# Rotary queries and keys made already turned, with VectorE's shuffle for the partners

### Which function is being tuned?

```python
q = (layernorm(x) @ Wq).reshape(B, T, 16, 64)     # two halves of 32 for each head
k = (layernorm(x) @ Wk).reshape(B, T, 4, 64)
v = (layernorm(x) @ Wv).reshape(B, T, 4, 64)
q1, q2, k1, k2 = rope(q1), rope(q2), rope(k1), rope(k2)   # o1 = x1*cos - x2*sin; o2 = x1*sin + x2*cos
diff = softmax(q1 @ k1.T * scale + mask) - lam * softmax(q2 @ k2.T * scale + mask)
out = groupnorm(diff @ v) * (1 - LAMBDA_INIT) @ Wo
```

### What was edited?

Queries and keys are projected with their columns on partitions, so that they come out already turned, in five blocks of two units by 256 tokens (`rp0` to `rp3` for queries, `rp4` for keys). A rotary partner now lies 16 partitions away, and VectorE's `stream_shuffle` brings it there. The row's factor lies along the free axis: it goes out to DRAM and comes back broadcast, and GpSimd multiplies the cosine and sine tables by it, once a round. GpSimd multiplies a query's shuffled partner by the sine and adds into `qT`; VectorE does both multiplications of the keys. Values get products of their own, `v0` in slot 2 and `v1` at the round's end. The context scores `x3` move from slot 5 to slot 6, and the group means from the ring of products to that of transposes. The input loads are reordered, the weights' centring in the first round uses PSUM banks of its own, and the load of the first experts' weights waits for the rotation's adds.

```diff
-    sums = [..., ["qa0", "qb0"], ["kv0"] + ["qx0", "qx1"], ["qa1"] + ["x0", "x1"], ["qb1"] + ["x2", "x3"],
-            ["kv1"], ["vx1"], ["h0"], ["gmean"] + ["h1"]]
+    sums = [..., ["v0", "rp4"], ["rp0"] + ["qx0", "qx1"], ["rp1"] + ["x0", "x1"], ["rp2"] + ["x2"],
+            ["rp3"] + ["x3"], ["vx1"], ["h0"], ["v1"] + ["h1"]]
-    turns[UNITS - 1] += ["pT2", "pT3"] * s3 + ["kT", "qT0"] * s1
-    turns[UNITS] += ["qT1", "qT2"] * s1
+    turns[UNITS - 1] += ["pT2", "pT3"] * s3
 # SyncE
+            if 1 in rd.stages:
+                sp.wait_ge(rooted[0], TT * (r + 2))
...
+                sp.dma_start(factors[0, :].rearrange("(t p) -> p t", p=P), rstd[:, 0:TT], ...).then_inc(factors_out, 16)
+                sp.wait_ge(factors_out, 16 * (r + 2))
+                sp.dma_start(rbc[:, :], factors.broadcast_to([P, T])).then_inc(factors_in, 16)
 # GpSimd
+            def rope(m):
+                emptied(pool, sums, f"rp{m}")
+                if m < 4:
+                    a, b, to = rope1[:, m % 2, :, :], rope2[:, m % 2, :, :], qT[:, 2 * m:2 * m + 2, :]
+                    nc.gpsimd.tensor_tensor(b, b, sinr[:, :].unsqueeze(1).broadcast_to([P, 2, T]), ALU.mult).then_inc(sine_in, 1)
...
+                else:
+                    a, b, to = rope_k[:, 0, :, :], rope_k[:, 1, :, :], kT[:, :, :]
+                if s2:
+                    pool.wait_ge(head_full[1], (r * UNITS + (2 * m + 2 if m < 4 else UNITS)) * 2)
+                nc.gpsimd.tensor_tensor(to, a, b, ALU.add).then_inc(rope_sum, 1)
+            def tables():
+                pool.wait_ge(factors_in, 16 * (r + 2))
+                nc.gpsimd.tensor_tensor(cosr[:, :], tab[:, COS:COS + T], rbc[:, :], ALU.mult)
+                nc.gpsimd.tensor_tensor(sinr[:, :], tab[:, SIN:SIN + T], rbc[:, :], ALU.mult).then_inc(tabled, 1)
...
             for s in range(2, UNITS):
                 if s2:
                     shares(s)
                 if s1:
-                    for k in {2: [0, 1], 3: [2], 4: [3], 5: [4], 6: [5]}.get(s, []):
+                    if s == 2:
+                        tables()
+                    for k in {3: [0], 4: [1], 5: [2], 6: [4], 7: [3]}.get(s, []):
                         rope(k)
 # ScalarE
-            weights(2, 3)
+            weights(2)
             unit(6)
+            weights(3)
...
-                halves(turns, "kT", kT[:, :, :])
-                halves(turns, "qT0", qT[:, 0:2, :])
...
 # VectorE
+            def rope(m):
+                if m == 4:
+                    dve.wait_ge(tabled, r + 2)
...
+                src, cos = ps.rearrange("p (u t) -> p u t", u=2), cosr[:, :].unsqueeze(1).broadcast_to([P, 2, T])
+                if m == 4:
+                    sin = sinr[:, :].unsqueeze(1).broadcast_to([P, 2, T])
+                    vec.stream_shuffle(rope_k[:, 1, :, :], src, OTHER)
+                    vec.scalar_tensor_tensor(out=rope_k[:, 0, :, :], in0=src, scalar=-SCALE, ..., in1=cos).then_inc(k_shuffled, 1)
...
+                    vec.scalar_tensor_tensor(out=rope_k[:, 1, :, :], in0=rope_k[:, 1, :, :], scalar=-SCALE, ..., in1=sin).then_inc(freed, 1)
+                else:
+                    vec.stream_shuffle(rope2[:, m % 2, :, :], src, OTHER)
+                    vec.tensor_tensor(rope1[:, m % 2, :, :], src, cos, ALU.mult).then_inc(freed, 1)
...
             if s1:
-                rope(0)
-                rope(1)
+                rope(4)
             unit(3)
             if s1:
-                rope(2)
+                rope(0)
...
-            lowest_context(2, 3)
+            lowest_context(2)
...
             unit(6)
+            lowest_context(3)
             if s3 and not last:
                 normal_weights(0)
             if s3:
                 normal_weights(1)
             if s1:
-                rope(5)
+                rope(3)
             unit(7)
 # TensorE
+            def value(t):
+                product(f"v{t}", [[(xT[:, c, t * P:(t + 1) * P], wqkv_sb[:, c, 0:KV * HD]) for c in range(KC)]], KV * HD)
+            def rotary(b):
+                at = (KV * HD if b == 4 else BANK + 2 * P * b)
+                product(f"rp{b}", [[(wqkv_sb[:, c, at + u * P:at + (u + 1) * P], xT[:, c, :]) for c in range(KC)]
+                                   for u in range(2)], T)
...
             if s1:
-                qkv(0, 0)
+                value(0)
             late(2)
             if s1:
-                qkv(0, 1)
+                rotary(4)
             visit(3)
             collect(1)
             if s1:
-                qkv(0, 2)
+                rotary(0)
...
             collect(6)
-            if s1:
-                pe.wait_ge(rope_sum, (r + 2) * (3 * TT))
-                turn("kT", [qk[:, t, (UNITS + g) * P:(UNITS + g + 1) * P] for g in range(2) for t in range(TT)])
-                turn_queries(0)
...
                 scores([(0, 0)])
-                turn_queries(1)
             collect(7)
             if s1:
-                turn_queries(2)
-                turn_queries(3)
+                value(1)
```

More of the change, by code:

```diff
@@ L24 @@
 NQKV = NQK + KV * HD
-ROPE_PARTS = [(0, 512), (512, 512), (1024, 256)]
+BLOCKS = 5
+OTHER = [d ^ DH // 2 for d in range(DH)]
 BANK = 512
@@ L96, in turn_names @@
     last = s3 and not s1 and not s2
[L97 to L100, removed]
+    turns = [["rT0", "rT1"] * s4, [], ["keyT"] * s4, [], [], [], [], ["pT0", "pT1"] * s3, [], ["gmean"] * s2]
+    sums = [["gvar", "kx0", "kx1", "vx0"] * s3, ["route0", "route1"] * s4 + ["wo0", "wo1"] * s3, ["v0", "rp4"] * s1,
+            ["rp0"] * s1 + ["qx0", "qx1"] * s3, ["rp1"] * s1 + ["x0", "x1"] * s3, ["rp2"] * s1 + ["x2"] * s3,
+            ["rp3"] * s1 + ["x3"] * s3, ["vx1"] * s3, ["h0"] * s3, ["v1"] * s1 + ["h1"] * s3]
     if stages == (1, 2):
         sums[0] = ["cpw", "cmw"]
-    if stages == (1,):
-        sums[0] = ["cp0", "cp1", "cm0", "cp2", "cm1", "cm2"]
     if last:
@@ L162, in at, with build @@
         return self.nc.alloc_sbuf_tensor_at(name, shape, FP32, offset=self.base + offset)
-def build(nc, x, xturn, ctx, wqkv, wo, wx, wr, cols, tabs, wexp, out, table, toks):
+def build(nc, x, xturn, ctx, wqkv, wo, wx, wr, cols, tabs, wexp, out, table, toks, factors):
     with ExitStack() as stack:
@@ L175, in build @@
         with ExitStack() as st:
[L176 removed]
+            attention(nc, st, psum, place, x, xturn, ctx, wqkv, wo, wx, wr, cols, tabs, wexp, out, table, factors, found, tab, w_slot, w_in)
         with ExitStack() as st:
@@ L192, in alone, with attention @@
     eng.nop(nofuse=True)
-def attention(nc, st, psum, place, x, xturn, ctx, wqkv, wo, wx, wr, cols, tabs, wexp, out, table, found, tab, w_slot, w_in):
+def attention(nc, st, psum, place, x, xturn, ctx, wqkv, wo, wx, wr, cols, tabs, wexp, out, table, factors, found, tab, w_slot, w_in):
     def sb(name, shape, dt=FP32):
@@ L200, in sem @@
         return st.enter_context(nc.semaphore(name))
-    slab = {name: place.at(name, shape, AT[name]) for name, shape in SLAB_PLAN if name not in ("pad", "spare")}
+    slab = {name: place.at(name, shape, AT[name]) for name, shape in SLAB_PLAN if name not in ("pad", "spare", "gap")}
     wqkv_sb, wo_sb, wx_sb = slab["wqkv_sb"], slab["wo_sb"], slab["wx_sb"]
@@ L216, in attention @@
     xt, ct, xn2, xT, part_sum = (slab[n] for n in ("xt", "ct", "xn2", "xT", "part"))
-    rope1, rope2, qk, qT, kT = (slab[n] for n in ("rope1", "rope2", "qk", "qT", "kT"))
+    rope1, rope2, rope_k, qT, kT = (slab[n] for n in ("rope1", "rope2", "rope_k", "qT", "kT"))
+    rbc, cosr, sinr = (slab[n] for n in ("rbc", "cosr", "sinr"))
     v, v_next, ex, diff, diffT = (slab[n] for n in ("v", "v_next", "ex", "diff", "diffT"))
@@ L241, in attention @@
     averager = sem("averager")
+    chunks_in, part_in, mean_in, centred = sem("chunks_in"), sem("part_in"), sem("mean_in"), sem("centred")
     full = {n: sem(f"bank{n}_full") for n in range(4, 8)}
@@ L246, in attention @@
                                               for n in ("measured", "stats", "ve_in", "rooted", "normed"))
-    k_roped, rope_sum = sem("k_roped"), sem("rope_sum")
+    rope_sum, tabled = sem("rope_sum"), sem("tabled")
+    factors_out, factors_in = sem("factors_out"), sem("factors_in")
+    sine_in, k_shuffled = sem("sine_in"), sem("k_shuffled")
     v_in = sem("v_in")
@@ L304, in rows_of, with projection @@
             return a[bass.ds(i * T, T), :].rearrange("(t p) d -> p t d", p=P)
-        sp.dma_start(xt[:, :, :], rows_of(x, 0)).then_inc(x_in, 16)
+        def projection(n):
+            s = slice(n * BANK, (n + 1) * BANK)
+            sp.dma_start(wqkv_sb[:, :, s], wqkv[:, :, s]).then_inc(wqkv_in[n], 16)
+        projection(0)
         sp.dma_start(tab[:, :], tabs).then_inc(consts_in, 16)
         sp.dma_start(col[:, :], cols).then_inc(consts_in, 16)
[L309 to L313, removed]
+        projection(1)
+        sp.dma_start(xT[:, :, :], xturn[0]).then_inc(xT_in, 16)
+        projection(2)
+        sp.dma_start(xt[:, :, :], rows_of(x, 0)).then_inc(x_in, 16)
```

(185 more changed lines are left out.)

51 lines of the change are left out of this document (7 added, 44 removed).

### Where does the old version spend its time?

How to read it: one execution, slowest core, us unless ns; L and a number is a source line. 1 busy time by engine, 2 the same in 40 slices (tenths; PEclk the granted TensorE clock), 3 DMA queues, 4 the chain that set the end, 5 groups by cost and what they waited for, 6 DMA issues and landing times. The chain is left out here.

```text
span 1821.7 us, 31003 instructions
## 1 busy us (share of the span) xinstructions
PE 1695.4 (93%) x9322; PEld 869.0 (48%) x9322; DVE 1292.4 (71%) x3638; ACT 856.6 (47%) x3014; POOL 702.7 (39%) x905
## 2 busy tenths in 40 slices
PE   6789999999999999999999999999999988489996
PEld 2444545455555555555555555555555444233332
DVE  4476787877777777778787878787878673665553
ACT  0464645455555555546464645464646451123221
POOL 2344444444444434343444444443434331124432
PEclk9789999999999999999999999999999989789998
DMA  5000111101010101010101010101000405399996
GB/s 210 18 24 12 36 37 36 36 35 36 35 36 35 36 24 47 23 47 23 47 23 47 23 47 23 47 23 47 23 36 12 193 12 231 104 349 374 375 367 189
DMA packets 47525, 153.88 MB, mean 84 GB/s; under 512 B 3888, under 2 KB 4144, under 8 KB 47216
## 3 DMA queue, kind: packets, MB, share of 16 engines
q1 hardware_dynamic: 40304, 135.41, 19.4%
q0 software_dynamic: 7168, 17.83, 4.1%
HBM read 126.47 MB, written 26.76 MB: 84 GB/s over the span
## 5 line engine op out<-in xcount | busy, mean ns | idle before, releaser
L432 POOL TENSOR_SCALAR ex<-ex,rden 128x128 f32<-128x128 f32 (+1 forms) x512 | 405.5, 809 | 526.5 <-DVE cmul L729 526.2
L490 ACT ACTIVATE ex<-psum,low 128x128 f32<-128x128 f32 (+1 forms) x1024 | 417.7, 423 | 397.8 <-DVE low L720 397.8
L1002 PE MATMUL psum<-wqkv_sb,xT 128*128 128x512 f32 x768 | 353.1, 604 | 1.8 <-DVE wqkv_sb L845 1.8
L720 DVE TENSOR_REDUCE low<-psum 128x2 f32<-128x256 f32 (+1 forms) x512 | 259.3, 548 | 74.1 <-PE psum L1035 74.1
L1002 PE MATMUL psum<-wo_sb,oT 128*128 128x512 f32 x512 | 228.0, 599 | 9.2 <-ACT pexp L530 4.7
L738 DVE SCALAR_TENSOR_TENSOR diff<-ex,cmul 128x128 f32<-128x128 f32 (+1 forms) x512 | 190.4, 432 | 40.3 <-POOL ex L432 40.1
L1002 PEld LDWEIGHTS psum<-wqkv_sb,xT 128*128 128x128 f32 x768 | 139.4, 191 | 154.9 <-issue 154.9
L490 ACT ACTIVATION_READ_ACCUMULATOR ex<-psum,low 128x1 f32 x1024 | 212.6, 208 | 0.0
L411 POOL TENSOR_SCALAR ve<-mv 128x1 f32<-128x1 f32 x96 | 21.8, 227 | 358.5 <-DVE mv L679 358.2
L498 ACT COPY diffT<-psum 128x384 f32<-128x384 f32 x256 | 111.3, 495 | 88.4 <-PE psum L1012 87.6
L1002 PEld LDWEIGHTS psum<-wo_sb,oT 128*128 128x128 f32 x512 | 95.4, 191 | 120.2 <-issue 113.6
(11 more groups left out here) (178 smaller groups left out, 2382.7 us busy)
## 6 DMA issues: line engine op xcount, KB each, us to landing
w_slot<-wexp SPq DMA_DIRECT2D x32, 1536.0 KB, 16.8
w_slot<-wexp SPq DMA_DIRECT2D x32, 768.0 KB, 18.6
table<-row SPq DMA_DIRECT2D x16, 576.0 KB, 2.9
xt<-x SPq DMA_DIRECT2D x16, 512.0 KB, 3.2
xT<-xturn SPq DMA_DIRECT2D x16, 512.0 KB, 3.2
ct<-ctx SPq DMA_DIRECT2D x16, 512.0 KB, 3.2
x<-x SPq DMA_DIRECT2D x16, 512.0 KB, 3.2
out<-x SPq DMA_DIRECT2D x16, 512.0 KB, 2.8
```

What stands on the lines that cost most here:

```text
L432: ins = nc.gpsimd.tensor_scalar(ex[:, j % 2, 2 * h, s], ex[:, j % 2, 2 * h, s], rden[:, j % 2, k:k + 1], None, ALU.mult)
L490: ins = nc.scalar.activation(ex[:, j % 2, q, s], psum[:, q, s], ACT.Exp, bias=low[:, j % 2, k:k + 1], scale=-1.0, accum_out=den[:, j % 2, ...
L720: ins = vec.tensor_reduce(low[:, j % 2, at:at + 2], psum[:, 2 * h:2 * h + 2, t * P:P + 2 * t * P], AX.X, ALU.min)
L1002: return nc.tensor.matmul(out_, lhsT, rhs, start=start, stop=stop)
```

### How fast was the old version?

| what | value |
|---|---|
| profiled execution, its own time | 1823.49 us |
| its span | 1821.7 us |
| TensorE, VectorE, ScalarE, GpSimd busy in the span | 93%, 71%, 47%, 39% |
| the same from 500 to 600 us | 98.2%, 76.7%, 56.5%, 42.8%, clock granted 1.00 |
| transposes of queries and keys | 320, eight back to back 1.09 us |
| adds of GpSimd for the rotation, 512 wide | 1.27 us |
| last transposes of queries before the experts | near 1418 us |

### What happened to the run time?

New time over old: 1.0817, so slower.

The changed kernel takes 1972.36 us (median of four runs, 1970.59 to 1975.16) against 1822.76 us: 149.6 us more, ratio 1.0817 with a 95% interval of 1.0805 to 1.083. The forecast was 1842 us, 1802 to 1866.

What follows compares the result with a forecast made beforehand. TensorE was taken to bound the kernel, two neighbours nearly as late. 1.6 + 0.6 + 2.1 - 1.7 is 2.6 us a round, 36 us over 14 rounds, less 3; for overlap taken as 20 us slower: 1842 us, range 1802 to 1866.

Steps and rivals of the forecast that it cites:

- TensorE's own work falls by about 1.5 us a round: Steady round: 20 transposes fewer (about 2.6 us), half banks of values at 1.89 us, rotary blocks some 0.2 us dearer each.
- The first query block starts 1.6 us later: Keys' turning: VectorE waits for GpSimd's scaled tables, starts near 440.0, frees the bank near 442.3; TensorE stands about 1.6 us later.
- the minimum comes 2 us later: Sixth slot to seventh visit: moved last scores and VectorE's work ahead delay the minimum that began at 476.57 some 2 us.
- The transposes' absence gives back about 1 us at the end: Round's end: the transposes gone from there give back about 1 us against the waits.
- The first round gives back 3 us: First round: its transposes vanish, which gives back 3 us once.
- the term 0.6 us a round: Second term of the per-round sum: 0.6 us added, with no place in the kernel named for it.
- the 1.7 us taken off: Last term of the per-round sum: 1.7 us subtracted as gain, with no source named in the sum.
- its sum, 1855 us: Whole kernel: the forecast's summed time before it was cut to 1842 us because parts of the waits may overlap.

### Why was the prediction right in direction and wrong in size?

The main cause of the loss: TensorE takes its products in a fixed order, and the change ties them to results that come late. The largest is the factors' trip through DRAM in front of the keys' turning: the first query block waits 4.02 us in a middle round and up to 10.3 us in the first. With the factors made earlier the kernel took 1915.77 us instead of 1972.36, and with tables that need no trip (they leave the scaling by rows out) 1903.97. With the last context scores put back as well as the factors early it took 1885.26, and with GpSimd's passes also moved off VectorE's differences (and the factors' store issued earlier) 1858.83; the kernel before took 1823.67 beside that. In that order 56.6, 30.5 and 26.4 us of the 149.6 come back; the scores put back alone gave only 20.2, so the shares depend on the order. Some 35 us remain, and no run takes them apart.

- *TensorE's own work falls by about 1.5 us a round.* The sizes were right: a half bank of values takes 1.89 us, a rotary block 3.72 us. The saving does not show in the time, because TensorE then stands waiting for VectorE, which is not earlier. Even with all the repairs above a round takes 94.28 us against 92.68.
- *The first query block starts 1.6 us later, because GpSimd makes the tables only behind its shares and VectorE's three passes hold the bank.* This is the step that failed most: its mechanism was right, but it put the factors' trip through DRAM and the clock behind the wait at nothing. The wait was 4.02 us. The 1 KB store of factors and the load behind it came back 1.94 us after the shares had ended (store issued at 883.25, load at 891.23, tables at 896.76 us). With tables that need no trip the block started 11.2 us after its round's first product (843.89 and 855.05 us) in place of 9.6 before, 1.5 us later, as the 1.6 forecast had it; with the trip it is 13.2, 3.6 us later. And the idle TensorE lost its clock: the block behind the wait took 5.37 us in place of 3.72, with 0.50 granted at its start. Together the stretch from the transposes of the routing keys in slot 2 to those of unit 2's difference in slot 3 takes 18.76 us in a middle round (784.66 to 803.42), against 13.41 before: 5.35 us more. Some of the wait is the kernel's own choice: the keys' third pass reads only SBUF, yet TensorE gets the bank only behind it, about 0.9 us after the second pass has ended; no run hands the bank on earlier.
- *In the sixth and seventh slot the minimum comes 2 us later.* It came 2.4 us later, of which 0.9 us is a cause that the forecast did not name: two normalising passes took 1.83 us in place of 0.92 beside GpSimd's add of the keys. And TensorE met the delay elsewhere: it waited 2.47 us for the bank that the last turning still held, the two products behind it took 4.3 us from start to start on the slow clock (839.11 to 843.38 us) in place of 2.8, and 0.67 us were lost in front of the moved scores. What failed here is taking the delay of one VectorE pass for the whole price; the ring of banks and the clock stood behind it. With the scores put back alone these waits went, and the kernel took 1952.15 us in place of 1972.36.
- *The transposes' absence gives back about 1 us at the end.* From the last product with the values to the group means it was 2.40 us and is 3.52 us. The second half of values fills the gap with 1.99 us, and VectorE, late from a difference that took 3.35 us in place of 1.40, hands over the means 0.73 us after that.
- *The first round gives back 3 us.* It lost: with nothing to hide the trip, TensorE waits 10.27 us in the first round and 8.27 us in the second, and the group means of round 0 come 19.4 us later than before (146.22 against 126.83 us). With tables that need no trip they came at 125.42 us.
- *What the forecast did not have at all* is that GpSimd's passes hold VectorE up: differences beside GpSimd's two-operand passes took 2.31 to 3.34 us in place of 1.40, and all went back to 1.40 when the passes were moved. GpSimd's own 512-wide passes took 1.27 to 1.33 us there, so VectorE paid nearly all of it. The Trainium skill, "GPSIMD Engine Reference", section "Specifications", names contention of GpSimd with VectorE instructions in a 2-port perf mode or with two inputs in SBUF; the differences have two, and their rows agree, with the sizes just given. The normalising passes have one tensor in SBUF and were held up too; no run shows in which mode they ran. The trace of the kernel before had the sign already: two differences of a round took 1.70 and 1.79 us there (at 441.37 and 477.78), each beside an add of GpSimd.

Of the forecast's sum, the term 0.6 us a round stands in no step, and the 1.7 us taken off is neither the 1.5 us of work nor that together with the 1 us at the end. The forecast also cut its sum, 1855 us, to 1842 on the thought that waits may overlap. The runs show the other side of that: with one wait taken away, smaller ones showed behind it.

### What carries over to other kernels?

When a tuned engine runs without a break, price a change by the latest of the results that it will newly wait for, not by the work it saves: follow each new dependence through its transfers, engine order and bank turns. A small transfer that goes out and comes back is a chain of its own and is issued as soon as its data exist. An idle stretch that a change makes in TensorE can cost the slow clock on top. Work given to GpSimd with two operands is placed away from VectorE's passes that read SBUF; the passes here that read PSUM kept their time (two minima took 1.02 us beside such a pass, at 826.73 in the trace after, and 1.00 without).

### What did the runs show of the hardware that was not expected?

- A 1 KB store of 256 single numbers held the queue's next step for 8.0 us (883.25 to 891.23), and the load of the same 1 KB to 128 partitions took 5.0 us in the median, where loads of 512 KB took 3.2 us in the kernel before. The Trainium skill, "DMA: Bandwidth & Descriptors", section "Rules for kernel authors", says that a transfer whose last dimension is strided becomes one descriptor for each element. The store here writes single numbers 128 apart, and the profile agrees: packets under 512 bytes rise from 3888 to 8496, 288 more in each of 16 rounds, of which the store's elements would be 256.
- The length of the wait did not alone decide the clock. Behind waits of 1.79 to 1.94 us, with the tables made from constants, the granted clock fell in 2 of 14 rounds (0.53 from 855 to 857 us); behind waits of 2.9 to 4.6 us, in the changed kernel, it fell in 13 of 14 and held once, behind 3.46 us.
